# One transformer layer on eight cores: order of the normalization's loads and copies, a second bank for turned rows, and another placing of scatter and shared steps

### What is the reference?

```python
# x: (4, 2048, 2048); 16 query heads, 4 key/value heads of 128; 8 experts, top 2
def reference(x, Wq, Wk, Wv, Wo, router_w, w_gate, w_up, w_down, sw_gate, sw_up, sw_down, shared_gate_w):
    xn = layernorm(x)
    # linear attention, causal
    q, k, v = heads(xn @ Wq.T), heads(xn @ Wk.T), heads(xn @ Wv.T)
    q, k = elu(rope(q)) + 1, elu(rope(k)) + 1
    # state += k v^T ; z += k ; out = (q . state) / (q . z + 1e-6), token by token
    attn = scan(step, (q, k, v)) @ Wo.T
    # mixture of experts
    shared = (silu(xn @ sw_gate) * (xn @ sw_up)) @ sw_down        # SI = 5632
    probs = softmax(xn @ router_w.T)
    top_w, top_i = top_k(probs, 2); top_w /= sum(top_w)
    expert_out[e] = (silu(xn @ w_gate[e]) * (xn @ w_up[e])) @ w_down[e]   # I = 1408
    routed = sum over the two chosen experts of top_w * expert_out
    ffn = routed + sigmoid(xn @ shared_gate_w) * shared
    return x + attn + ffn
```

### Which lines change?

- The prefix loads move from ScalarE's queue to SyncE's, prefix and main chunk by turns, each pair waiting for the main chunk two before.
- ScalarE copies the turned main chunk of two iterations back before the prefix copies, and the two reciprocal roots stand apart.
- The scatter step `sx` moves from the projection pair q = 1 to q = 3, and within a pair the rope rotations and the key turns stand in another order.
- Reloading the first three main chunks moves from right behind the scatter to the first state copy.
- The second half of a turned row goes to one of the three banks of the routed products instead of the bank of the first half.
- The rate by which routed and shared steps are merged is 0.330 instead of 0.310, and is lowered until at most 13 shared steps are left over.
- Visits get an `ORDER`, here the identity.

```diff
@@ -49,18 +49,22 @@
             return sizes
 
 
-VSIZE = visit_sizes()
-NV = len(VSIZE)
+
+RSIZE = visit_sizes()
+NV = len(RSIZE)
+RROW = [128 * sum((n + 127) // 128 for n in RSIZE[:j]) for j in range(NV + 1)]
+NSLOT = RROW[NV]
+ORDER = list(range(NV))
+VSIZE = [RSIZE[r] for r in ORDER]
 VSUB = [(n + 127) // 128 for n in VSIZE]
-VROW = [128 * sum(VSUB[:j]) for j in range(NV + 1)]
-NSLOT = VROW[NV]
+VROW = [RROW[r] for r in ORDER]
 NU = SI // IFF
 PIECE = 2048
 
 THIRD = [(0, 4), (4, 8), (8, 11)]
 NRING = 11
 
-RATE = 0.310
+RATE = 0.330
 TAIL = 13
 
 EARLY = 4
@@ -94,16 +98,18 @@
     for oc in range(N_PK // 2, N_ITEM // 2):
         first = 2 * oc
         q = oc - N_PK // 2
-        cell = [("pj", first, 0)]
         more = min(first - 1 - rotated, 3) if q >= 2 else 0
-        cell += [("rt", rotated + k, 0) for k in range(min(more, 2))]
-        cell.append(("pj", first + 1, 0))
-        cell += [("rt", rotated + k, 0) for k in range(2, more)]
-        rotated += max(more, 0)
-        if rotated >= N_PK and q >= 6 and q - 6 < TCH:
-            c = q - 6
-            cell = [("kt", c, 0)] + cell[:1] + [("sm", c, 0)] + cell[1:] + [("sm", c, 1)]
-        if q == 1:
+        rt = [("rt", rotated + k, 0) for k in range(max(more, 0))]
+        rotated += len(rt)
+        c = q - 6
+        turn = rotated - len(rt) >= N_PK and 0 <= c < TCH
+
+        lead = rt[:1] if len(rt) == 3 else []
+        rest = rt[len(lead):]
+        cell = lead + ([("kt", c, 0)] if turn else []) + [("pj", first, 0)] + rest[:1]
+        cell += ([("sm", c, 0)] if turn else []) + [("pj", first + 1, 0)] + rest[1:]
+        cell += [("sm", c, 1)] if turn else []
+        if q == 3:
             cell.append(("sx", 0, 0))
         cells.append(cell)
     cells.append([("vp", 1, ct) for ct in range(TCH)] + [("rt", n, 0) for n in range(rotated, N_ITEM)] + [("cp", 0, 0)])
@@ -146,25 +152,34 @@
         return (14.6, 2.1) if kind == "sg" else (20.1, 2.88)
 
 
-    held = 11.0
-    ri = si = 0
-    after_down = False
-    while ri < len(routed):
-        us, mb = cost(routed[ri])
-        late = held < mb
-        if si < len(shared) - TAIL and (late or (after_down and routed[ri][0] != "rx")):
-            us, mb = cost(shared[si])
-            order.append(shared[si])
-            si += 1
-            after_down = False
-        else:
-            kind, j, ft = routed[ri]
-            after_down = (after_down and kind == "rx") or (kind == "rd" and (VSUB[j] < 4 or ft % 2 == 1))
-            order.append(routed[ri])
-            ri += 1
-        held = min(NRING * 1.05, max(held - mb, 0.0) + RATE * us)
-
-    for n, step in enumerate(shared[si:]):
+
+    def merge(rate):
+        steps, held = [], 11.0
+        ri = si = 0
+        after_down = False
+        while ri < len(routed):
+            us, mb = cost(routed[ri])
+            late = held < mb
+            if si < len(shared) - TAIL and (late or (after_down and routed[ri][0] != "rx")):
+                us, mb = cost(shared[si])
+                steps.append(shared[si])
+                si += 1
+                after_down = False
+            else:
+                kind, j, ft = routed[ri]
+                after_down = (after_down and kind == "rx") or (kind == "rd" and (VSUB[j] < 4 or ft % 2 == 1))
+                steps.append(routed[ri])
+                ri += 1
+            held = min(NRING * 1.05, max(held - mb, 0.0) + rate * us)
+        return steps, shared[si:]
+
+    rate = RATE
+    while len(merge(rate)[1]) > TAIL:
+        rate -= 0.002
+    steps, rest = merge(rate)
+    order += steps
+
+    for n, step in enumerate(rest):
         order.append(step)
         if n >= 4 and n % 2 == 0 and n - 4 < TCH:
             order += [("cg", n - 4, 0), ("cg", n - 3, 0)]
@@ -296,6 +311,7 @@
     PS = [nc.alloc_psum_tensor("ps%d" % i, [128, 512], F32) for i in range(7)]
     PT = nc.alloc_psum_tensor("pt", [128, 1024], BF16)
     PT2 = PS[6].bitcast(BF16)
+    PSB = [p.bitcast(BF16) for p in PS]
 
 
     def oa(ct, lo=0, hi=DM):
@@ -383,6 +399,11 @@
         return bass.AP(t, col, [[t.shape[1], 128], [s1, n1], [s2, n2]])
 
     RBANK = [0, 1, 4]
+
+    def turn_bank(n):
+
+        return RBANK[(sum(VSUB[s[1]] for s in SCHED[:n] if s[0] == "rd") + 1) % 3]
+
     PAIRS = [[2, 3], [5, 6]]
     WO_BANK = [2, 3, 5, 6]
     WO_CT = [5, 6, 7, 0, 1, 2, 3, 4]
@@ -600,23 +621,38 @@
                                        start=(cc == 0), stop=(cc == 15))
                     ins.then_inc(s_grp, 1)
 
-            def routed_x(xs, sub, n):
+
+            turned = {}
+
+            def turned_copied(bank):
+                if bank in turned:
+                    t.wait_ge(s_xe, turned.pop(bank))
+
+            def routed_x(xs, j, n):
                 t.wait_ge(s_xrow[xs % 2], 16 * (xs // 2 + 1))
                 if before(n, "kt"):
                     t.wait_ge(s_ktev, before(n, "kt"))
+                if xs:
+                    t.wait_ge(s_xe, 2 * xs - 1)
+                bank = turn_bank(n)
                 for hh in range(2):
-                    if xs or hh:
-                        t.wait_ge(s_xe, 2 * xs + hh)
+                    if hh:
+                        turned_copied(bank)
+                        dq = sum(VSUB[s[1]] for s in SCHED[:n] if s[0] == "rd")
+                        if dq >= 2:
+                            t.wait_ge(s_yev, dq - 1)
                     for k in range(8):
                         ic = hh * 8 + k
-                        ins = t.transpose(PT[:, k * 128:(k + 1) * 128], xrow(xs)[:, ic * 128:(ic + 1) * 128],
-                                          IDB[:, :])
+                        ins = t.transpose((PSB[bank] if hh else PT)[:, k * 128:(k + 1) * 128],
+                                          xrow(xs)[:, ic * 128:(ic + 1) * 128], IDB[:, :])
                     ins.then_inc(s_grp, 1)
+                turned[bank] = 2 * xs + 2
 
             def routed_gate_up(j, i, n, p):
                 k, nt = j * IFCH + i, VSIZE[j]
                 if i == 0:
                     t.wait_ge(s_xe, 2 * sum(VSUB[:j + 1]))
+                    turned.clear()
                     if j:
                         t.wait_ge(s_yev, 4 * sum(VSUB[:j]))
                 loaded(p)
@@ -644,6 +680,7 @@
                     dq = 4 * sum(VSUB[:j]) + ft * VSUB[j] + sub
                     if dq >= 3:
                         t.wait_ge(s_yev, dq - 2)
+                    turned_copied(RBANK[dq % 3])
                     for i in range(IFCH):
                         ins = t.matmul(PS[RBANK[dq % 3]][:, :], hr(j, i * VM + sub * 128, i * VM + sub * 128 + 128),
                                        piece(p + i // 4)[:, (i % 4) * 512:(i % 4 + 1) * 512],
@@ -710,7 +747,7 @@
                 elif kind == "wo":
                     output(a, p)
                 elif kind == "rx":
-                    routed_x(xs, b, n)
+                    routed_x(xs, a, n)
                     xs += 1
                 elif kind == "rg":
                     routed_gate_up(a, b, n, p)
@@ -943,13 +980,14 @@
                     o = oa(ct, fq * 512, (fq + 1) * 512)
                     v.tensor_tensor(o, o, PS[WO_BANK[(fq * TCH + k) % 4]][:, :], ALU.add).then_inc(s_woev, 1)
 
-            def routed_x(xs, j, sub, g):
+            def routed_x(xs, j, sub, n, g):
+                src = (PT, PSB[turn_bank(n)])
                 cols = min(128, VSIZE[j] - sub * 128)
                 for hh in range(2):
                     v.wait_ge(s_grp, g + hh + 1)
                     dst = OAB if j < EARLY else KV
                     v.tensor_copy(bass.AP(dst, hh * 8 * VM + sub * 128, [[dst.shape[1], 128], [VM, 8], [1, cols]]),
-                                  bass.AP(PT, 0, [[PT.shape[1], 128], [128, 8], [1, cols]])).then_inc(s_xe, 1)
+                                  bass.AP(src[hh], 0, [[src[hh].shape[1], 128], [128, 8], [1, cols]])).then_inc(s_xe, 1)
 
             def routed_h(j, i, g):
                 k, nt = j * IFCH + i, VSIZE[j]
@@ -1003,7 +1041,7 @@
                 elif kind == "wo":
                     wo_add(a, g)
                 elif kind == "rx":
-                    routed_x(xs, a, b, g)
+                    routed_x(xs, a, b, n, g)
                     xs += 1
                 elif kind == "rg":
                     routed_h(a, b, g)
@@ -1015,11 +1053,6 @@
                     combine(a)
 
         def prog_scalar(s):
-            def load_prefix(pc):
-                if pc >= 3:
-                    s.wait_ge(s_xnp, pc - 2)
-                s.dma_start(xslot(pc), d_xp[pc * 128:(pc + 1) * 128, :]).then_inc(s_xp[pc % 3], 16)
-
             def rstd(k):
                 s.wait_ge(s_var, k + 1)
                 s.activation(STAT[:, 4 * k + 2:4 * k + 3], STAT[:, 4 * k + 1:4 * k + 2], AF.Ln, bias=EPS2[:, 0:1])
@@ -1027,20 +1060,8 @@
                 s.activation(STAT[:, 4 * k + 3:4 * k + 4], STAT[:, 4 * k + 2:4 * k + 3], AF.Exp,
                              scale=-0.5).then_inc(s_rstd, 1)
 
-            for pc in range(3):
```

(39 more changed lines are left out.)

### What did one profiled run look like?

How to read it: one execution, slowest core, us unless ns; L and a number is a source line. 1 busy time by engine, 2 the same in 40 slices (tenths; PEclk the granted TensorE clock), 3 DMA queues, 4 the chain that set the end, 5 groups by cost and what they waited for, 6 DMA issues and landing times.

```text
span 2649.1 us, 32578 instructions; the slowest of 8 cores (2633.3 to 2649.1 us)
## 1 busy us (share of the span) xinstructions
PE 2351.3 (89%) x12436; PEld 1194.1 (45%) x12436; DVE 564.7 (21%) x1020; ACT 450.2 (17%) x737; POOL 498.3 (19%) x601
## 2 busy tenths in 40 slices
PE   3496689889989899699989999798989979999999
PEld 3462334334444344345454645446444444444444
DVE  5520543222122211111001010120001210253112
ACT  2211334323424333001101111000100000000000
POOL 0012011112222121013231313213222222220000
PEclk8578889999999999799999999999989989999999
DMA  9759646657797888739999999989999899976443
GB/s 286 236 95 208 111 90 109 121 118 127 134 198 133 179 137 172 186 64 151 203 174 183 177 183 177 158 156 170 168 173 169 153 164 170 210 205 135 75 79 117
DMA packets 122054, 414.08 MB, mean 156 GB/s; under 512 B 13616, under 2 KB 14128, under 8 KB 116784
## 3 DMA queue, kind: packets, MB, share of 16 engines
q0 software_dynamic: 85968, 311.04, 70.0%
q1 hardware_dynamic: 25568, 75.79, 8.8%
q10 hardware_dynamic: 10368, 25.17, 2.7%
HBM read 630.67 MB, written 67.11 MB: 263 GB/s over the span
## 4 chain that ended last, share of the span: by engine, by line
PE 73%; DMA 14%; DVE 4%; issue 4%; DVEq 2%; ACT 2%; POOL 1%; SPq 0%; ACTq 0%; POOLq 0%
PE ps L667 21%; PE ps L684 11%; PE ps L648 11%; PE ps L627 9%; PE ps L635 9%; DMA WA<-sw_gate_up 5%; PE ps L496 4%; PE ps L598 3%; DMA OA<-x_main 2%; DMA WA<-x_prefix 2%; PE pt L612 1%; PE ps L517 1%; DMA WA<-w_down_b,U 1%; PE ps L459 1%; DMA WA<-sw_down_b 1%
## 5 line engine op out<-in xcount | busy, mean ns | idle before, releaser
L667 PE MATMUL ps<-XN,WA 128*128 128x512 bf16 x1696 | 374.3, 381 | 5.0 <-DMA WA<-sw_gate_up 5.0
L667 PEld LDWEIGHTS ps<-XN,WA 128*128 128x128 bf16 x1696 | 165.9, 98 | 205.9 <-issue 10.3
L667 PE MATMUL ps<-XN,U 128*128 128x512 bf16 x1120 | 249.4, 382 | 7.4 <-DMA U<-sw_gate_up 5.5
L1190 POOL DMA_INDIRECT WA<-w_gate_up,U x132 | 125.3, 949 | 456.5 <-PE ps L667 90.3
L966 DVE TENSOR_TENSOR A<-GS,ps 128x512 bf16<-128x512 f32 x88 | 60.5, 687 | 614.3 <-PE ps L667 614.3
L684 PE MATMUL ps<-U,A 128*128 128x512 bf16 x768 | 173.8, 385 | 13.7 <-DMA WA<-sw_down_b 6.2
L667 PEld LDWEIGHTS ps<-XN,U 128*128 128x128 bf16 x1120 | 109.8, 98 | 141.6 <-issue 13.4
L1118 ACT ACTIVATE GS<-ps 128x512 f32<-128x512 f32 x88 | 52.6, 597 | 594.1 <-PE ps L667 594.1
L1190 POOL DMA_INDIRECT U<-w_gate_up,U x110 | 104.2, 947 | 257.0 <-PE ps L648 58.6
L1127 ACT COPY YST<-ps 128x512 f32<-128x512 f32 x128 | 75.0, 586 | 443.1 <-PE ps L648 416.4
L684 PE MATMUL ps<-WA,A 128*128 128x512 bf16 x640 | 143.4, 382 | 3.5 <-DVE OA L979 3.5
(11 more groups left out here) (213 smaller groups left out, 2744.7 us busy)
## 6 DMA issues: line engine op xcount, KB each, us to landing
WA<-sw_gate_up POOLq DMA_DIRECT2D x53, 512.0 KB, 23.9
U<-sw_gate_up POOLq DMA_DIRECT2D x35, 512.0 KB, 21.9
OA<-x_main SPq DMA_DIRECT2D x16, 1024.0 KB, 27.8
x_slots<-YST SPq DMA_DIRECT2D x1, 16384.0 KB, 66.9
y_slots<-YST SPq DMA_DIRECT2D x64, 256.0 KB, 9.8
y_slots<-YST ACTq DMA_DIRECT2D x64, 256.0 KB, 9.5
U<-sw_down_a POOLq DMA_DIRECT2D x18, 512.0 KB, 21.5
WA<-x_prefix ACTq DMA_DIRECT2D x8, 1024.0 KB, 11.8
```

The source lines that it names most:

```text
L667: ins = t.matmul(PS[PAIRS[k % 2][half]][:, :], piece(p + half)[:, ic * 128:(ic + 1) * 128], XN[:, ic * NT + tt * 512:ic * NT + tt * 512 + ...
L1190: g.indirect_dma_start(piece(n, width), None, src.ap(), bass.IndirectOffsetOnAxis(ap=U32I[:, col:col + 1], axis=0)).then_inc(s_piece[n % N ...
```

### What were the times without the change?

| what | before |
| --- | --- |
| time, median of the runs | 2650.01 us |
| the profiled execution's own time | 2650.64 us |
| its span, slowest core (cores 2633.3 to 2649.1) | 2649.1 us |
| PE busy | 2351.3 us (89%) |
| DVE, ACT, POOL busy | 564.7, 450.2, 498.3 us |
| weight and gather queue (q0) | 311.04 MB, 70.0% of 16 engines |
| chain that ended last: PE, DMA, DVE, issue | 73%, 14%, 4%, 4% |
| `x_slots<-YST`, the zero store | 16384 KB, 66.9 us to landing |

### What happened to the run time?

Run time went down by 6.6%.

The changed kernel takes 2470.24 us (median of 4 runs, 2467.25 to 2494.12) against 2651.16 us (of the four times three lie between 2649.77 and 2652.31, the fourth is 2892.51): a ratio of 0.9337, 95% interval 0.9274 to 0.9399. That is 6.6% faster.

The account below looks back on a forecast made before the run. Bounds: a chain of loads, DVE statistics and TensorE turns to 165 us, then TensorE, then TensorE and piece loads from 1200 to 2300 us. Terms 30 + 18 + 9 + 13 = 70 gave 2580 us, range 2555 to 2618.

Parts of the forecast that it names:

- the merge: Stretch from 1200 to 2300 us: spreading the shared steps wins only the DMA's slack, about 25 us; put at 13 us.
- the second bank: Turned rows: half-row waits for the DVE copy, 23.0 us late, partly removed, partly back as piece waits; put at 9 us.
- the normalization: Before the first projection: loads in order of use 18 us, ScalarE's main copies first 12 us more; put at 30 us.
- the scatter: Query projections: two projections later, TensorE no longer waits 21.5 us for a wq piece queued behind it; put at 18 us.
- Both named causes: Normalization: loads in the order of use, 18 us, and ScalarE's main copies ahead of the prefix copies, 12 us more.
- the period: Normalization: chunk pairs follow each other every 13.8 us, less an estimated 1.5 us of each pair for the copy.
- the way to the other side: DMA alone sets the stretch to 2300 us, zero store meeting first weight loads eats the front gain: 2625 us; within 2% 0.27.

### Why was the prediction wrong: the gain was under-counted, most in the merge and the second bank?

The change made the kernel faster by 6.6%, from 2651 to 2470 us; forecast were 2580 us, with a range of 2555 to 2618. The direction was right and the size was not: 181 us instead of 70, the sum of 30 us for the normalization, 18 for the scatter, 9 for the second bank and 13 for the merge.

**The main cause of the outcome, the largest of five parts, is the new merge of routed and shared steps.** With the merge put back alone the changed kernel loses 59 us (ratio 0.9558 against 0.9337), and put alone into the kernel before it gains 71 us (ratio 0.9730, interval 0.9692 to 0.9769). The kernel before left 24 shared steps for the time after the last routed one, the changed one leaves 13 (the rate goes down to 0.264 to get there). The eleven that moved filled TensorE's gaps between the visits: between the output product and the last routed step its waits for weight pieces are 26.5 us in the changed kernel and 66.8 us with the old merge.

**The step that failed worst was the term for that merge, 13 us against 59 to 71 measured.** The prediction argued: TensorE and the piece loads are both near their limit from 1200 to 2300 us, the bytes do not change, so only the slack of the DMA inside that stretch, about 25 us, can be won. The mean share of that stretch is indeed 1.00. But a full share says nothing of what else could be put there. The stretch held 1064 us with TensorE idle for 80 of them, and behind it came a tail of 389 us with the DMA share at 0.60: two stretches with opposite limits. Shared steps need fewer bytes for each us of TensorE than the late visits do (by the cost table in the kernel, an estimate, 0.14 MB for each us against 0.36 for the gate and up steps of the visit of 416 rows, and more for smaller ones). With the whole change the stretch did 157 us more of TensorE's work in 108 us more, at a share of 0.97 and 168 GB/s instead of 171, and the tail was 181 us shorter. The description of the kernel before speaks of 13 shared steps behind all visits; that is the value of `TAIL`, and the schedule that the kernel builds leaves 24. The prediction never looked at the length of the tail, though the page of the kernel before shows it, as DMA shares of 7, 6, 4, 4 and 3 tenths in the last five of 40 slices beside 9 before them. The Trainium skill, Perfetto Trace Analysis, Optimization Strategy, has both halves of this: where the most-contended engine changes over time, "performance may be improved by interleaving those regimes"; and under Identifying the Most-Contended Engine it warns that with 16 DMA engines occupancy misleads. The runs agree with both, on core 5 and by ratio: 56 to 71 us for the interleaving, and a share that stood at 0.97 to 1.00 while TensorE's idle time fell from 80 to 31 us.

**The second bank was put at 9 us and is worth about 42** (2522.5 us without it, in a single time; 41.4 us by core 5's span). The prediction read TensorE's waits from 1000 us on only, found 23.0 us of waits for the copy of a turned half row, and discounted them because pieces are the limit there. The discount was right, even too small: with one bank again the stretch behind the output product is 1379.7 us against 1379.6, so there it gives nothing. What was missed is the same line ahead of 1000 us, 43.3 us in 17 waits, in a part where TensorE is the limit and nothing takes the time back. These fell to 3.2 us, and the output product started 34.5 us earlier than with one bank (43.6 us earlier by the trace of the kernel with the old merge, whose early part is the same program). Together with the waits of the rotations (below) they are about the 55.1 us won between the first projection and the output product. The Trainium skill, same page, Optimizing Tensor Performance, says that independent groups should go through different PSUM banks so that the copy of one overlaps the next; the early part agrees with it, the late part shows that it pays only where TensorE is what the rest waits for.

**The normalization was put at 30 us; the projection starts 54.6 us earlier** (110.7 instead of 165.3), of which 35 us reach the end by the ratios (26 for the loads, 9 for the copies) and 51 by core 5's span. Both named causes are real. With the loads in their old order and the copies in the new one it starts at 154.7 us, with the copies in their old order and the loads in the new one at 140.3: the copy order by itself wins 10.6 us, the load order by itself 25.0, and only both together 54.6. The step that failed is the period. The prediction kept 13.8 us for a pair of chunks and took an estimated 1.5 off for the copies, so 12.3; with the old copies it is indeed 13.8 us, and with both parts new the pairs follow at 7.5 to 12.7 us, 9.6 in the mean. That is the pace of VectorE's statistics, which then make up the chain of waits from 22 to 86 us (VectorE is busy 30.7 of the 35 us from 60 to 95). The gap of 1.8 us was not the whole price of the copy order: with it the granted clock was 0.50 from 60 to 95 us, without it 0.74, and the router's product for a chunk took 6.8 us or more for seven of eight chunks, against 3.6 to 4.5 us for six of eight chunks of the changed kernel. The Trainium skill, TensorE: Matmul & The Clock Gate, A second HAM failure mode, tells of a kernel whose clock goes up and down because TensorE is idle for short times between groups of matmuls. This case agrees only in part: the clock of the changed kernel goes up and down in this stage, with the 1.8 us gaps it stays down, and the kernel before, with waits of 4.1 to 7.4 us in the same window, was granted 0.60 and had the router's product done in 3.8 us. What sets the clock here is not shown.

**But the front gain does not reach the end whole.** Putting the load order back costs 44.0 us at the first projection and 27.2 at the output product; putting the copy order back, 29.6 and 11.9. Against the trace of the kernel with the old merge, whose early part is the same program, 36.3 and 21.0 are left. The wait that takes them, 20.2 us in the one trace and 10.2 in the other and absent from the two kernels with a part put back, is the one that the prediction thought gone.

**The scatter was put at 18 us and gives 13 to 21** (ratio, and core 5's span); that the number fits is in part luck. The mechanism of the prediction was: TensorE no longer waits 21.5 us for a weight piece queued behind the scatter. It still waits: 20.2 us on core 5, 8.4 to 20.8 us over cores 4 to 7, where the kernel before had 16.8 to 19.9. Since everything ahead came earlier, the scatter now waits for the 16 MB zero store, which is issued at 72.6 us, takes 92.4 us instead of 66.9, with the first weight loads issued meanwhile, and lands at 165; the prediction named that collision as the way to the other side, and here TensorE's wait behind it, 8 to 21 us, comes out of the front gain. With the old load order or the old copy order, where the first stage ends later, TensorE's wait is absent; with the scatter and the order of rotations put back it is 22.0 to 31.7 us, so the new place does shorten it, by about 12 us in the mean. About as much in waits came from the order of the rotations, to which the prediction gave no term: their waits for ScalarE fell from 24.2 to 8.6 us.

**What stays open.** The five parts put back one by one (merge, bank, loads, copies, scatter) lose 59 + 42 + 26 + 9 + 13 = 149 of 176 us (6.6% of 2656), and on core 5 by spans 57 + 41 + 29 + 22 + 21 = 171 of 189.5. The rest cannot be told from noise: the ratio of the whole change is known to 0.6%, or 17 us, and it stands in each of the five differences. For the same reason the sizes of the loads, the copies and the scatter part (26, 9 and 13 us) are rough, the more so as the intervals of the last two overlap with that of the whole change. Behind the output product core 5 gained 73.9 us; the merge alone gives 56.1 of them and the bank nothing, and where the others come from was not looked for. The scatter's place and the order of the rotations were not run apart, and the later reload of three main chunks was not run by itself.

### What carries over to other kernels?

A full DMA share in one stretch does not cap what can be won if another stretch has the opposite limit: look how long the tail is and what it waits for, and ask what of its work would fill the gaps of the stretch that is short of data. Read a wait over the whole span, and price it by the stretch it lies in: the same wait for a bank, 43 us early and 10 us late in the kernel with one bank, cost 35 to 44 us at the output product where TensorE was the limit and nothing where weight pieces were. When a first stage gets faster, look for what was issued late and long, here a 16 MB store, since it takes a part back.

### What was not expected of the hardware?

A gap of 1.8 us in every 13.8 us on TensorE went with a granted clock of 0.50 from 60 to 95 us, though TensorE was busy 29.6 of 35 us; in the changed kernel, busy 32.8 of 35 us, it was granted 0.74, and in the kernel before, busy only 16.3 of 35 us, 0.60. So a busier stretch had the lower clock (in part it is busier because each matmul takes longer at it). Removing a short wait was worth more than the wait: 29.6 us at the start of the projection against 17.2 us of waits for the copies (7 times, longest 4.5). The clock was not varied by itself, so how the 29.6 us divide between clock and waits is not settled.

The same store of 16 MB landed after 65.6 to 66.9 us in the three kernels that issue it at 46 to 49 us beside the prefix loads and had no weight load issued before it landed, and after 85.7 to 92.4 us in the five that issue it at 69 to 84 us and have the first weight loads issued meanwhile.
